# Attention masks moved from TensorE matmuls into VectorE's minimum, with four buffers of probabilities and transposes three steps behind

### Which function is being tuned?

```python
mod = (silu(c) @ wmod).reshape(8, 6, 1, -1)
sa, ca, ga, sb, cb, gb = (mod[:, i] for i in range(6))   # ga, gb pushed to at least 0.25 in size
h = layernorm(x) * (1 + ca) + sa
x = x + ga * attention(h)
h = layernorm(x) * (1 + cb) + sb
x = x + gb * ffn(h)        # 6144 wide gated SiLU, weights rounded to fp8
```

```python
allowed = where(c < WIN, c > r, c - WIN <= r)     # window 512, causal; nothing ahead of token 0
scores = einsum('bnqhrd,bnkhd->bnhrqk', q, kcat) / sqrt(128)
scores = where(allowed, scores, -1e30)
attn = softmax(scores)
out = einsum('bnhrqk,bnkhd->bnqhrd', attn, vcat)
```

### Which lines change?

The mask becomes one row of 640 entries per partition: the oldest block's mask, 384 zeros, and the diagonal block's mask. VectorE's reduce becomes one instruction, `tensor_tensor_reduce`, which adds the last w entries of it to the w scores in PSUM, writes the sum back in place and takes the minimum. TensorE's two mask matmuls per step are gone, and the score matmuls close their own groups. The probabilities get a fourth buffer. TensorE transposes step m - 3 in step m, and does so ahead of the scores and not behind the first dense part; ScalarE's copy, the product with the values and its eviction move by one step with it. The program gets 259 ScalarE steps instead of 258.

```diff
@@ -282,8 +281,10 @@
 
     O_Q = O_B + 32768
     q_fm = sb("q_fm", [128, 2, 4, 512], BF16, O_Q)
-    s_p = sb("s_p", [128, 3, 640], BF16, O_Q + 8192)
+    s_p = [sb("s_p%d" % i, [128, 640], BF16, off) for i, off in
+           enumerate((O_Q + 8192, O_Q + 9472, O_Q + 10752, O_S + 256))]
     s_pt = sb("s_pt", [128, 2, 5, 4, 128], BF16, O_Q + 12032)
+    s_mask = sb("s_mask", [128, 640], BF16, O_Q + 22272)
     ds_b = sb("ds_b", [128, 512], F32, O_Q + 16384)
     sy = sb("sy", [128, 4, 512], BF16, O_Q + 19456)
 
...
@@ -883,6 +884,17 @@
 
         for m in range(NSL):
             todo = PLAN[m]
+            if 3 <= m < 259:
+                it = m - 3
+                nb = key_blocks(it // 4 % 16)
+                e.wait_ge(at_nm, it + 1)
+                if it >= 1:
+                    e.wait_ge(at_te, it)
+                for b in range(nb):
+                    mm = e.transpose(
+                        bank(4).bitcast(BF16)[:, b * 128:(b + 1) * 128],
+                        s_p[it % 4][:, b * 128:(b + 1) * 128], id_bf[:, :])
+                mm.then_inc(at_tr, 1)
             if m < 256:
                 j, r = m // 16, m % 4
                 g, qc = j // 4, m // 4 % 16
@@ -891,7 +903,6 @@
                     e.wait_ge(dt_fr[q % 2], q // 2 + 1)
                 if m == 0:
                     e.wait_ge(kb_d, 1)
-                    e.wait_ge(d_m, 16)
                     e.wait_ge(ln_ea, 32)
                     e.wait_ge(ln_ed, 32)
                 elif m % 64 == 0:
@@ -903,36 +914,20 @@
                 o = m % 2 * 1024
                 ql = q_fm[:, j % 2, r, qc % 4 * 128:(qc % 4 + 1) * 128]
                 n = min(nb, 4)
-                e.matmul(PSf[:, o:o + 128 * n], ql,
-                         k_fm[g][:, c0 * 128:(c0 + n) * 128],
-                         start=True, stop=False, skip_group_check=True)
+                mm = e.matmul(PSf[:, o:o + 128 * n], ql,
+                              k_fm[g][:, c0 * 128:(c0 + n) * 128],
+                              start=True, stop=True, skip_group_check=True)
                 if nb == 5:
-                    e.matmul(PSf[:, o + 512:o + 640], ql,
-                             k_fm[g][:, qc * 128:(qc + 1) * 128],
-                             start=True, stop=False, skip_group_check=True)
-                    e.matmul(PSf[:, o:o + 128], id_bf[:, :], s_mask[:, 0, :],
-                             start=False, stop=True, skip_group_check=True)
-                o += 128 * (nb - 1)
-                e.matmul(PSf[:, o:o + 128], id_bf[:, :], s_mask[:, 1, :],
-                         start=False, stop=True, skip_group_check=True
-                         ).then_inc(at_qk, 1)
+                    mm = e.matmul(PSf[:, o + 512:o + 640], ql,
+                                  k_fm[g][:, qc * 128:(qc + 1) * 128],
+                                  start=True, stop=True, skip_group_check=True)
+                mm.then_inc(at_qk, 1)
             if todo:
                 dense(*todo[0])
-            if 2 <= m < 258:
-                it = m - 2
-                nb = key_blocks(it // 4 % 16)
-                e.wait_ge(at_nm, it + 1)
-                if it >= 1:
-                    e.wait_ge(at_te, it)
-                for b in range(nb):
-                    mm = e.transpose(
-                        bank(4).bitcast(BF16)[:, b * 128:(b + 1) * 128],
-                        s_p[:, it % 3, b * 128:(b + 1) * 128], id_bf[:, :])
-                mm.then_inc(at_tr, 1)
             for part in todo[1:]:
                 dense(*part)
-            if m >= 6 and (m - 6) % 4 == 0 and m - 6 < 256:
-                k = (m - 6) // 4
+            if m >= 7 and (m - 7) % 4 == 0 and m - 7 < 256:
+                k = (m - 7) // 4
                 g, qc = k // 16, k % 16
                 nb = key_blocks(qc)
                 c0 = qc - nb + 1
@@ -1354,10 +1349,13 @@
                 shift(3, m)
             if m < 256:
                 w = 128 * key_blocks(m // 4 % 16)
+                scores = PSf[:, m % 2 * 1024:m % 2 * 1024 + w]
+                if m == 0:
+                    e.wait_ge(d_m, 16)
                 e.wait_ge(at_qk, m + 1)
-                e.tensor_reduce(negmax[:, m % 2:m % 2 + 1],
-                                PSf[:, m % 2 * 1024:m % 2 * 1024 + w], AX.X,
-                                ALU.min).then_inc(at_mx, 1)
+                e.tensor_tensor_reduce(scores, scores, s_mask[:, 640 - w:640], 1.0, 3.0e38,
+                                       ALU.add, ALU.min,
+                                       negmax[:, m % 2:m % 2 + 1]).then_inc(at_mx, 1)
             if 1 <= m < 257:
                 it = m - 1
                 w = 128 * key_blocks(it // 4 % 16)
@@ -1365,11 +1363,11 @@
                 mark(e.reciprocal(rsum[:, it % 2:it % 2 + 1],
                                   esum[:, it % 2:it % 2 + 1]))
                 settle()
-                e.tensor_scalar(s_p[:, it % 3, 0:w], s_p[:, it % 3, 0:w],
+                e.tensor_scalar(s_p[it % 4][:, 0:w], s_p[it % 4][:, 0:w],
                                 rsum[:, it % 2:it % 2 + 1], None,
                                 ALU.mult).then_inc(at_nm, 1)
-            if m >= 7 and (m - 7) % 4 == 0 and m - 7 < 256:
-                k = (m - 7) // 4
+            if m >= 8 and (m - 8) % 4 == 0 and m - 8 < 256:
+                k = (m - 8) // 4
                 g, qc = k // 16, k % 16
                 e.wait_ge(at_av, k + 1)
                 e.tensor_scalar(
@@ -1814,9 +1812,9 @@
                 tt, kh = tile[1:]
                 for L in range(8 * kh - 16, 8 * kh - 8, 2):
                     ln1_evict(16 * (tt + 1) + L)
-        for m in range(258):
-            if m >= 2:
-                it = m - 2
+        for m in range(259):
+            if m >= 3:
+                it = m - 3
                 quad = it // 4
                 nb = key_blocks(quad % 16)
                 e.wait_ge(at_tr, it + 1)
@@ -1828,9 +1826,9 @@
             if m < 256:
                 w = 128 * key_blocks(m // 4 % 16)
                 e.wait_ge(at_mx, m + 1)
-                if m >= 3:
-                    e.wait_ge(at_tr, m - 2)
-                e.activation(s_p[:, m % 3, 0:w],
+                if m >= 4:
+                    e.wait_ge(at_tr, m - 3)
+                e.activation(s_p[m % 4][:, 0:w],
                              PSf[:, m % 2 * 1024:m % 2 * 1024 + w],
                              AF.Exp, bias=negmax[:, m % 2:m % 2 + 1],
                              scale=-1.0,
...
 def _host_consts():
     i = np.arange(128)[:, None]
     j = np.arange(128)[None, :]
-    mask = np.zeros((128, 2, 128), np.float32)
-    mask[:, 0, :] = np.where(j > i, 0.0, BIG)
-    mask[:, 1, :] = np.where(j <= i, 0.0, BIG)
+    mask = np.zeros((128, 640), np.float32)
+    mask[:, :128] = np.where(j > i, 0.0, BIG)
+    mask[:, 512:] = np.where(j <= i, 0.0, BIG)
     return mask, np.eye(128, dtype=np.float32)
```

More of the change, by code:

```diff
@@ L212, in build @@
     ident = dram("ident", [128, 128], F32, "ExternalInput")
-    mask = dram("mask", [128, 2, 128], F32, "ExternalInput")
+    mask = dram("mask", [128, 640], F32, "ExternalInput")
     yout = dram("y", [T, D], F32, "ExternalOutput")
@@ L227, in build @@
     id_bf = sb("id_bf", [128, 128], BF16, O_S)
-    s_mask = sb("s_mask", [128, 2, 128], BF16, O_S + 256)
-    nmr = sb("nmr", [128, 32], F32, O_S + 768)
+    nmr = sb("nmr", [128, 32], F32, O_S + 3744)
     cvec = sb("cvec", [128, 16], F32, O_S + 1536)
@@ L565, in gpsimd_program @@
         e.dma_start(id_bf[:, :], ident).then_inc(d_k, 16)
-        e.dma_start(s_mask[:, :, :], mask).then_inc(d_m, 16)
+        e.dma_start(s_mask[:, :], mask).then_inc(d_m, 16)
         def load_ca(s):
@@ L1920, in build @@
     stack.close()
+    mybir.codegen_inst_isa_subclasses(nc)
     return nc
```

### Where does the old version spend its time?

One profiled execution on the slowest core, in us unless ns is written; L12 is line 12 of the kernel. 1 busy time (PEld: TensorE's weight loads), 2 busy tenths in 40 slices (PEclk: granted clock), 3 DMA queues, 4 the chain that ended last, 5 costly groups with the idle time before them and its releaser, 6 DMA issues.

```text
span 2729.7 us, 43626 instructions; the slowest of 8 cores (2720.9 to 2729.7 us)
## 1 busy us (share of the span) xinstructions
PE 2615.7 (96%) x14884; PEld 1269.1 (46%) x14884; DVE 1631.6 (60%) x2551; ACT 834.3 (31%) x1545; POOL 250.6 (9%) x439
## 2 busy tenths in 40 slices
PE   2699999999899999999999999999999999999998
PEld 1354555555544444444444444444444444444443
DVE  2444777777866677763444434344354767676764
ACT  0322767777623342222222222222222101111000
POOL 1002000000000000000000000000000122222222
PEclk9799999999999999999999999999999999999999
DMA  9976344319533564736465464655632787879774
GB/s 182 223 145 102 63 82 75 63 32 151 128 145 146 142 97 58 113 58 69 52 66 63 56 71 46 67 60 60 100 50 35 228 223 218 237 203 248 214 192 134
DMA packets 91396, 320.70 MB, mean 117 GB/s; under 512 B 12336, under 2 KB 37040, under 8 KB 79536
## 3 DMA queue, kind: packets, MB, share of 16 engines
q0 software_dynamic: 45824, 184.68, 43.6%
q1 hardware_dynamic: 45360, 133.25, 14.8%
HBM read 425.98 MB, written 89.13 MB: 189 GB/s over the span
## 4 chain that ended last, share of the span: by engine, by line
PE 91%; DVE 2%; issue 2%; ACT 2%; DMA 2%; another core or an unknown queue 1%; DVEq 0%; SPq 0%; ACTq 0%; POOLq 0%
PE PSf L962 63%; PE PSf L844 8%; PE PSf L835 7%; PE PSf L943 2%; PE PSf L928 2%; PE PSf L810 2%; PE PSf L819 2%; PE PSf L906 2%; DMA xs<-x 1%; PE PSf L731 1%; ACT s_p L1833 1%; PE PSf L767 1%; PE PSf L916 0%; DMA ws<-wmod 0%
## 5 line engine op out<-in xcount | busy, mean ns | idle before, releaser
L962 PE MATMUL PSf<-s,tw 128*128 128x512 bf16 x1536 | 362.8, 379 | 0.0
L962 PE MATMUL PSf<-h2b,gu 128*128 128x512 bf16 x1536 | 362.8, 379 | 0.0
L962 PE MATMUL PSf<-h2b,tw 128*128 128x512 bf16 x1536 | 355.3, 379 | 3.0 <-DVE h2b L1402 3.0
L1451 DVE TENSOR_TENSOR PSf<-PSf,p5s 128x512 f32<-128x512 f32 x128 | 89.0, 696 | 310.8 <-ACT PSf L1869 310.7
L1883 ACT ACTIVATE sy<-PSf,gsus 128x512 bf16<-128x512 f32 x192 | 131.4, 687 | 458.3 <-PE PSf L962 255.1
L962 PEld LDWEIGHTS PSf<-h2b,tw 128*128 128x128 bf16 x1536 | 150.1, 98 | 183.6 <-issue 3.7
L962 PEld LDWEIGHTS PSf<-h2b,gu 128*128 128x128 fp8e4 x1536 | 150.3, 98 | 181.2
L962 PEld LDWEIGHTS PSf<-s,tw 128*128 128x128 bf16 x1536 | 150.3, 98 | 181.2
L1853 ACT COPY PSf<-PSf 128x512 f32<-128x512 f32 x128 | 73.0, 570 | 516.4 <-PE PSf L962 516.4
L844 PE MATMUL PSf<-wos,at 128*128 128x512 bf16 x1024 | 226.1, 379 | 0.0
L1358 DVE TENSOR_REDUCE negmax<-PSf 128x1 f32<-128x640 f32 (+4 forms) x256 | 188.3, 736 | 49.5 <-PE PSf L916 47.9
(11 more groups left out here) (130 smaller groups left out, 3255.7 us busy)
## 6 DMA issues: line engine op xcount, KB each, us to landing
f<-fz SPq DMA_DIRECT2D x64, 768.0 KB, 10.2
yt<-y POOLq DMA_DIRECT2D x128, 256.0 KB, 7.0
y<-yt POOLq DMA_DIRECT2D x128, 256.0 KB, 6.5
wb<-wmod POOLq DMA_DIRECT2D x12, 2048.0 KB, 15.8
fz<-fst SPq DMA_DIRECT2D x192, 128.0 KB, 3.8
x1c<-x SPq DMA_DIRECT2D x16, 1024.0 KB, 4.8
y<-x1c SPq DMA_DIRECT2D x16, 1024.0 KB, 3.8
gu<-gw POOLq DMA_DIRECT2D x48, 256.0 KB, 9.8
```

What stands on the lines that cost most here:

```text
L962: mm = e.matmul(bank(b), w[kc], act[kc], start=(begin and kc == 0), stop=(end and kc == last), skip_group_check=True)
L1451: e.tensor_tensor(bank(1 + 4 * i), bank(1 + 4 * i), p5s[:, i, :], ALU.add).then_inc(wx_d, 1)
```

### What were the times without the change?

| | us |
|---|---|
| median of 3 runs | 2729.22 (2728.74 to 2729.51) |
| the profiled execution | 2731.26 |
| its span, slowest core | 2729.7 |
| TensorE busy | 2615.7 (96%) |
| VectorE busy | 1631.6 (60%) |
| ScalarE busy | 834.3 (31%) |
| reduce to the minimum, 256 instructions | 188.3 |
| exponential, 256 instructions | 187.6 |

### What was expected?

TensorE was taken to set the attention's pace, VectorE close behind. Saving 2.5 us in each of six middle stretches, about 1 in the first, losing 2 in the last: 15 + 1 - 2 = 14 us, giving 2715 us, range 2701 to 2730.

### Did it help?

Run time went up by 1.2%.

| | before | after |
|---|---|---|
| median, us | 2728.98 | 2763.88 |
| ratio to before | | 1.0122, 95% interval 1.0098 to 1.0146 |
| profiled execution, us | 2731.26 | 2768.39 |
| its span, slowest core | 2729.7 | 2766.8 |
| span of core 1 | 2729.7 | 2745.2 |

The change costs 1.22%, about 33 us, where 14 us of gain were forecast. One of the four executions of after took 3094.35 us, with the four cores of one die at a granted clock of about 0.87; the ratio leaves such executions out, the median does not. The ratio rests on 2759.34, 2759.36 and 2768.39 us, and the last is the profiled one. The other two executions alone are 1.11% above before.

A forecast was written before the change was run, and what follows sets the result against it.

The forecast's parts named there:

- transposes three steps behind wait for older probabilities: Attention, TensorE: transposes wait for a product scaled a step earlier, so 1.4 us idle per middle stretch may shrink.
- the masks' 24.6 us of TensorE: Attention, TensorE: mask matmuls removed, 24.6 us in all, about 3.1 us per 61 us stretch, nearly all on the path.
- VectorE's cost: Attention, VectorE: fused minimum costs 0.15 us more a step, 4.8 us a stretch, taking VectorE to 53 us.
- The 53 ns: VectorE's fused minimum: estimated extra time, from the 749 and 696 ns groups with one input more and less.
- The strongest other side: Fused instruction costs 0.3 us or more extra, 77 us in all; VectorE bounds, about 2738 us; slower by over 0.2%: 0.15.

### Why the kernel became slower, and why the forecast missed

The forecast was 2715 us, in a range of 2701 to 2730; the kernel took 2763.88 us, 1.0122 times the time of before.

**The main cause is the place of the transposes, first in TensorE's step.** With the masks left on TensorE and only the order changed (transposes three steps behind and first, four buffers) the kernel took 1.0122 times the time of before, the ratio of the whole change (each within 0.0024). With the whole change and only the transposes put back behind the first dense part it took 1.0016, so 29 of the 33 us lie in the place. The transposes need the copy of the previous ones out of their one PSUM place. ScalarE does that copy behind the exponential of the step before, and that exponential needs scores that TensorE wrote two steps earlier. In the trace that trip, from the start of the scores to the start of the next transposes, takes 3.63 us where VectorE has an eviction in front of the minimum: scores and eviction (0.99 to the start of the minimum), minimum and its read-out (0.89), exponential (0.88), copy (0.59), and the hops between. TensorE has 1.42 us of work in a step (transposes 0.28, scores 0.28, dense part 0.86); with the transposes first, 2.56 us of it lie between those two points. The transposes waited 50.8 us for the copy, against 1.0 us before. Behind the dense part the same wait has one step's work more, 3.98 us, and the trip fits nearly always: with the transposes put back there, the wait for the copy fell to 5.9 us. Cutting 0.43 us from each copy, by leaving out most of what it copies, took about 20 us off the changed kernel.

**The forecast said that transposes three steps behind wait for older probabilities, so that TensorE's idle time may shrink. This step failed.** It looked at one of the two waits of the transposes, the one for scaled probabilities, which did vanish (8.2 us before). It did not look at the other, for the copy, nor at what stands ahead of the copy in ScalarE's list. Going one step deeper gave that wait no room at all, since the copy moved in ScalarE's list along with the transposes; going to the head of the step took 1.42 us of room away. TensorE's idle time in 488 us went from 18.8 to 50.9 us.

**The forecast said that the masks' 24.6 us of TensorE are nearly all on the path. This failed as well.** The matmuls did vanish: a step's dense part follows 0.06 us behind the last score matmul. But with the order of before, moving the masks changed the time by a ratio of 0.9993 (0.9984 to 1.0002), and leaving them out with no cost to VectorE gave 0.9980, which is 5.5 us. A TensorE that is 96% busy in the attention was taken for the only bound. With the masks out it has 4.8 us more idle (a core of the kernel without masks) or 7.4 us more (masks moved), and its clock falls: on these cores the mean granted clock went from 0.99 and 1.00 to 0.98 and 0.97 in the two halves of the attention, which is 9.8 us. Of the 24.6 us that would leave a gain of 10.0 and 7.4 us, where the attention of these cores, from first to last minimum, became 6.2 and 2.3 us shorter. The 4 to 5 us between the two are open; the clock's rounding alone is worth 2.4 us for each 0.01 in a half.

**VectorE's cost was put too high.** The forecast was 0.15 us a step, 38 us in all, with VectorE busy for 53 us of a 61 us stretch. The 53 ns in it were read as the price of one more input, but both of the groups compared read one PSUM and one SBUF tensor; the slower one applies a factor per partition besides. The fused instruction measured 829 ns against 819, and its 142 ns read-out is shown at the same start as the reciprocal that follows, so it mostly overlaps. With only the masks moved VectorE was busy 49.5 us per 61 us, against 48.8 before. With the mask matmuls kept and only that instruction swapped in, the kernel took 4.9 us more. The Trainium skill, in "VectorE: DVE Perf Modes", section "Two Vector instructions with no wait between them", says that an operation that also writes out its accumulator is two instructions; the trace agrees, with 256 reads of 142 ns beside 256 fused ones. The strongest other side that was named, a fused instruction of 0.3 us or more extra, was the wrong one: the loss came without any such cost.

**Clock.** The whole change has 0.97 in both halves of the attention on core 1, and the kernel with the order alone 0.94 and 0.97 on its slowest core. The lower level makes matmuls longer: in the kernel with only the masks moved, one of 512 columns took 0.63 us where the granted clock was 0.50, and 0.38 us at the full 2.4 GHz. The Trainium skill, in "TensorE: Matmul & The Clock Gate", section "What's actually happening", says that the clock is let through at full or half rate by how busy TensorE has recently been. The trace agrees with the half rate in that stretch. The reading near 0.8 on two cores of the changed kernel is neither of the two rates.

**Open:** the changed kernel with its transposes back behind the dense part is still at 1.0016, while the masks alone are at 0.9993. What differs is the depth of three steps with four buffers. Its scores wait 28.8 us for exponentials, against 8.5 us where only the masks were moved, but depth alone was not run. Of the 33 us, by these ratios, some 29 are the place of the transposes and some 6 the depth and the fourth buffer, less the 2 that moving the masks gained.

### What carries over to other kernels?

When work on an in-order engine is moved to an earlier place, list every wait that it carries, and for each follow the releaser's own list back to the work of this engine: if that work is n steps old, the whole trip has to fit in n steps less what now no longer stands in front. Going deeper in the pipeline does not help a wait whose releaser moves along with it. And short matmuls taken from an engine that is 96% busy are worth their time only if the other trips have slack: here 24.6 us of them brought 5.5; a kernel that simply leaves them out measures what the move can bring at most, before anything is built.

### What was not expected of the hardware?

- The read-out of VectorE's accumulator costs next to nothing in a full list: 142 ns shown, and 4.9 us over 256 steps for the read, the second input and the write back into PSUM together, which is 19 ns a step.
- The mask matmuls may have helped to keep the clock up. The two kernels that have them in the order of before show 0.99 or 1.00 in each half of the attention; the two that do not show 0.98 and 0.97 on the cores read, and 0.97 to 0.99 on others. Where TensorE waited more, with the transposes first, the clock fell to 0.94 with the masks on TensorE too.
- In one execution two cores of the same die had a granted clock near 0.8 for the first 150 us of the attention while their neighbours stood at 0.9 and above. In windows of one microsecond on core 3 it is 0.81 from 253 to 310 us, in one of them with TensorE not busy at all, and then 0.50. 0.81 is neither 1.2 nor 2.4 GHz, and nothing in these runs says where it comes from.
